# A routed-expert layer in a fused transformer kernel: weights applied as rows leave PSUM, and gathers that add into the residual

**Trace summary.** How to read it: one execution, slowest core, us unless ns; L and a number is a source line. 1 busy time by engine, 2 the same in 40 slices (tenths; PEclk the granted TensorE clock), 3 DMA queues, 4 the chain that set the end, 5 groups by cost and what they waited for, 6 DMA issues and landing times.

```text
span 1121.0 us, 22422 instructions
## 1 busy us (share of the span) xinstructions
PE 979.7 (87%) x7332; PEld 795.3 (71%) x7332; DVE 663.0 (59%) x1589; ACT 433.3 (39%) x900; POOL 335.2 (30%) x270
## 2 busy tenths in 40 slices
PE   7489989999389999999999999669799999785764
PEld 6368867887278888888888888635467777574533
DVE  0476636778754444444444444379689999455546
ACT  1145546675022222222222222135467777464214
POOL 0000000223452715157150600173155555031105
PEclk9799989999689999999999999979989999896977
DMA  7401135332365234142330000054201111300343
GB/s 280 154 38 47 54 110 174 111 102 81 108 170 198 69 122 156 44 156 66 128 142 29 30 30 25 29 159 148 82 19 43 43 43 43 110 2 33 104 154 111
DMA packets 68780, 104.85 MB, mean 94 GB/s; under 512 B 15093, under 2 KB 53717, under 8 KB 66365
## 3 DMA queue, kind: packets, MB, share of 16 engines
q1 hardware_dynamic: 51613, 54.97, 16.0%
q0 software_dynamic: 5904, 34.61, 8.7%
q10 hardware_dynamic: 11184, 14.20, 3.5%
HBM read 74.60 MB, written 30.41 MB: 94 GB/s over the span
## 4 chain that ended last, share of the span: by engine, by line
PE 77%; DVE 9%; DMA 5%; ACT 3%; issue 3%; POOL 1%; SPq 0%; DVEq 0%; POOLq 0%; ACTq 0%
PE psum L1783 21%; PE psum L1798 11%; PE psum L1633 6%; PE psum L1873 5%; PE psum L1898 4%; PE psum L1791 3%; PE psum L1911 3%; PE psum L1685 3%; PE psum L1699 2%; PE psum L1656 2%; DMA h_scratch<-wexp 1%; PE psum L1920 1%; PE psum L2011 1%; PE psum L1953 1%; PE psum L1927 1%
## 5 line engine op out<-in xcount | busy, mean ns | idle before, releaser
L1266 DVE TENSOR_TENSOR work<-work,psum 128x512 f32<-128x512 f32 x86 | 59.1, 688 | 213.6 <-ACT work L765 213.6
L1783 PE MATMUL psum<-w_high,xT_high 128*128 x344 | 138.7, 403 | 1.1 <-DVE xT_low L1260 1.1
L1783 PE MATMUL psum<-w_low,xT_high 128*128 x344 | 135.3, 393 | 0.0
L1783 PE MATMUL psum<-w_high,xT_low 128*128 x344 | 135.1, 393 | 0.0
L765 ACT ACTIVATE work<-psum 128x512 f32<-128x512 f32 x86 | 51.5, 599 | 206.8 <-PE psum L1783 206.8
L1798 PE MATMUL psum<-w_high,hidT_high 128*128 x344 | 103.4, 301 | 0.6 <-DVE hidT_low L1273 0.6
L1798 PE MATMUL psum<-w_low,hidT_high 128*128 x344 | 96.1, 279 | 0.0
L1798 PE MATMUL psum<-w_high,hidT_low 128*128 x344 | 95.9, 279 | 0.0
L558 POOL TENSOR_TENSOR w_low<-big,w_high 128x6144 fp32r<-128x6144 f32 x7 | 94.2, 13453 | 0.6
L556 POOL CAST w_high<-big 128x6144 fp32r<-128x6144 f32 x7 | 37.2, 5321 | 188.0 <-PE psum L1798 177.9
L1783 PEld LDWEIGHTS psum<-w_low,xT_high 128*128 128x128 f32 x344 | 65.0, 189 | 14.1
(11 more groups left out here) (292 smaller groups left out, 2274.2 us busy)
## 6 DMA issues: line engine op xcount, KB each, us to landing
big<-in_w_gu POOLq DMA_DIRECT2D x7, 2048.0 KB, 8.4
work<-v_scratch SPq DMA_DIRECT2D x32, 256.0 KB
big<-in_w_down POOLq DMA_DIRECT2D x7, 1024.0 KB, 10.7
work<-slot_in_scratch SPq DMA_DIRECT2D x43, 128.0 KB, 2.1
slot_out_scratch<-work ACTq DMA_DIRECT2D x43, 128.0 KB, 1.7
v_scratch<-work SPq DMA_DIRECT2D x18, 256.0 KB, 2.0
work<-in_rope SPq DMA_DIRECT2D x18, 192.0 KB, 2.4
work<-in_patches SPq DMA_DIRECT2D x4, 768.0 KB, 7.7
```

The source lines that it names most:

```text
L1266: nc.vector.tensor_tensor(hid[:, s, :], sil[:, s, :], psum[:, 2 * s + 1, :], ALU.mult).then_inc(S("hid_ready"), 1)
L1783: m = nc.tensor.matmul(psum[:, 2 * half + a, :], f32r(x_[:, s, k, :]), f32r(w_[:, ds(at + k * 2 * F + a * F + half * 512, 512)]), start=(k ...
```

**Starting point.**

| what | before |
|---|---|
| median of 3 runs | 1124.94 us (1121.96 to 1125.11) |
| the profiled execution, time | 1122.79 us |
| the profiled execution, span | 1121.0 us |
| TensorE busy with matmuls | 979.7 us (87%) |
| VectorE busy | 663.0 us (59%) |
| ScalarE busy | 433.3 us (39%) |
| GpSimd busy | 335.2 us (30%) |
| the 36 gathers (L570), busy | 34.6 us, from 723.2 to 769.7 |
| packets' bytes | 104.85 MB, mean 94 GB/s |

**Task.**

```python
h = h + _L0_attn_ref(_layernorm(h, axis=-1), ...)
h = h + _L0_ffn_ref(_layernorm(h, axis=-1), ...)
h = h + _L1_attn_ref(_layernorm(h, axis=-1), ...)
...
def _L0_ffn_ref(x, w_gate, w_gate_up, w_down):
    E, K = (8, 2)
    gate_logits = x @ w_gate
    gate_probs = jax.nn.softmax(gate_logits, axis=-1)
    topk_vals, topk_idx = jax.lax.top_k(gate_probs, K)
    masked = jnp.sum(jax.nn.one_hot(topk_idx, E, dtype=gate_probs.dtype) * topk_vals[..., None], axis=-2)
    denom = jnp.maximum(jnp.sum(masked, axis=-1, keepdims=True), EPS)
    gate_probs = masked / denom
    gu = jnp.einsum('bsd,edh->ebsh', x, w_gate_up)
    g, u = jnp.split(gu, 2, axis=-1)
    act = jax.nn.silu(g) * u
    expert_out = jnp.einsum('ebsf,efd->ebsd', act, w_down)
    return jnp.einsum('bse,ebsd->bsd', gate_probs, expert_out)
```

**Change tried.** Three things are done otherwise.

1. A row that is scattered to its expert carries its eight router logits and minus the half-sum of its two best ones, so that it is 265 floats wide where it was 256. In the expert loop ScalarE takes, for each slot tile, the tanh of the logit of the tile's expert plus that number, VectorE maps it to 0.5 + 0.5 tanh, which is the weight of the row, and ScalarE multiplies by it as the output leaves PSUM.
2. The gathers add into `h` in SBUF, by an indirect DMA with an add. The two slots of a row are sorted: the pass over the lower ones waits for the stores of the tiles of the first seven experts, the pass over the higher ones for those of all tiles that hold rows, by counts that VectorE puts in `ys_tab`.
3. `combine_tile` takes only the statistics. The scratch of outputs is filled with zeros early (5.6 MB), and some small steps of VectorE and ScalarE for the former weights (`gmix`, `gsum`, `gates`) go away.

```diff
+ROW = D + EXPERTS + 1
+XT_AT = 536
...
-        xs_d = dram("slot_in_scratch", [EXPERTS * REGION, D])
+        xs_d = dram("slot_in_scratch", [EXPERTS * REGION, ROW])
...
-        xn2_places = (*(work[:, 3948 + n * D:3948 + (n + 1) * D] for n in range(RING - 2)), xbuf[:, 0:D], xbuf[:, D:2 * D])
+        xn2_pairs = (*(view(work, 3948 + 2 * n * ROW, 2, ROW) for n in range(RING // 2 - 1)), view(xbuf, 0, 2, ROW))
+
+        def xn2_row(t):
+            return xn2_pairs[t % RING // 2][:, t % 2, :]
 
         def xn2(t):
-            return xn2_places[t % RING]
+            return xn2_row(t)[:, 0:D]
+
+        def row_logits(t):
+            return xn2_pairs[t % RING // 2][:, :, D:D + EXPERTS]
+
+        def row_mean(t):
+            return xn2_pairs[t % RING // 2][:, :, D + EXPERTS]
...
+        gate_of = view(work, 9760, SLOT_TILES)
...
+        SCATTERED = 32 * (TILES // RING)
+        LOW_ADDED = SCATTERED + 16 * (TILES // RING)
+        ADDED = LOW_ADDED + 16 * (TILES // RING)
...
-                sp.wait_ge(S("xsT_ps"), j + 1)
+                if j < 2:
+                    sp.wait_ge(S("xsT_ps"), j + 1)
+                else:
+                    sp.wait_ge(S("gate_tanh"), j - 1)
                 sp.dma_start(xsl[:, s, :], xs_d[ds(row, P), :]).then_inc(S(f"xsl_ld{s}"), 16)
...
-                    nc.gpsimd.indirect_dma_start(xs_d, bass.IndirectOffsetOnAxis(slot[:, t, k:k + 1], 0), xn2(t), None).then_inc(S(f"xs_st{t % RING}"), 16)
+                    nc.gpsimd.indirect_dma_start(xs_d, bass.IndirectOffsetOnAxis(slot[:, t, k:k + 1], 0), xn2_row(t), None).then_inc(S(f"xs_st{t % RING}"), 16)
...
             pool.wait_ge(S("h2_ld"), 32 * TILES)
-            for s in range(2):
-                pool.wait_ge(S(f"ys_st{s}"), 16 * ((SLOT_TILES + 1 - s) // 2 + 1))
-            for t in range(TILES):
-                if t >= RING:
-                    pool.wait_ge(S("combined"), t - RING + 1)
-                for k in range(2):
-                    nc.gpsimd.indirect_dma_start(yg[:, k, t, :], None, ys_d, bass.IndirectOffsetOnAxis(ys_slot[:, t, k:k + 1], 0)).then_inc(S(f"xs_st{t % RING}"), 16)
+            pool.wait_ge(S("dve_did"), DID["ys_tab_ready"])
+            for k in range(2):
+                for s in range(2):
+                    stored = pool.value_load(ys_tab[0:1, k, s:s + 1], min_val=16, max_val=16 * (SLOT_TILES // 2 + 2))
+                    pool.wait_ge(S(f"ys_st{s}"), stored)
+                    pool.sem_inc(S("passed"), 1)
+                for r in range(RING):
+                    pool.wait_ge(S(f"xs_st{r}"), LOW_ADDED if k else SCATTERED)
+                for t in range(TILES):
+                    nc.gpsimd.indirect_dma_start(h[:, t, :], None, ys_d, bass.IndirectOffsetOnAxis(ys_slot[:, t, k:k + 1], 0),
+                                                 compute_op=ALU.add).then_inc(S(f"xs_st{t // (TILES // RING)}"), 16)
...
+            act.dma_start(ys_d.rearrange("(t p) d -> p t d", p=P), zeros[:, 0:D].unsqueeze(1).to_broadcast([P, SLOT_TILES, D])).then_inc(S("zero_st"), 16)
...
-            act.wait_ge(S("dve_did"), DID["gmix_ready"])
-            nc.scalar.activation(gmix, gmix, ACT.Exp).then_inc(S("act_did"), 1)
...
+                expert = act.value_load(moe_tab[0:1, 0, j:j + 1], min_val=1, max_val=EXPERTS)
+                nc.scalar.activation(gate_of[:, j:j + 1], xsl[:, s, ds(expert + (D - 1), 1)], ACT.Tanh, bias=xsl[:, s, D + EXPERTS:ROW]).then_inc(S("gate_tanh"), 1)
...
                 act.wait_ge(S(f"ys_st{s}"), 16 * (i + 1))
-                nc.scalar.activation(yst[:, s, :], psum[:, 7, 0:D], ACT.Copy).then_inc(S("y_ready"), 1)
+                act.wait_ge(S("gate_ready"), j + 1)
+                nc.scalar.activation(yst[:, s, :], psum[:, 7, 0:D], ACT.Copy, scale=gate_of[:, j:j + 1]).then_inc(S("y_ready"), 1)
...
-                return nc.vector.tensor_copy(lg[:, t:t + n, :], psum[:, bank, at:at + n * EXPERTS].rearrange("p (t e) -> p t e", t=n))
+                logits = psum[:, bank, at:at + n * EXPERTS].rearrange("p (t e) -> p t e", t=n)
+                nc.vector.tensor_copy(row_logits(t), logits)
+                return nc.vector.tensor_scalar(lg[:, t:t + n, :], logits, 0.5, None, ALU.mult)
...
+                step(nc.vector.scalar_tensor_tensor(out=row_mean(t), in0=top2[:, rows, 0], scalar=-1.0, in1=top2[:, rows, 1], op0=ALU.mult, op1=ALU.subtract))
...
-            step(nc.vector.tensor_tensor(gmix, top2[:, :, 1], top2[:, :, 0], ALU.subtract))
-            dve.sem_inc(S("dve_did"), 1)
...
+            def halve_gate(j):
+                dve.wait_ge(S("gate_tanh"), j + 1)
+                nc.vector.tensor_scalar(gate_of[:, j:j + 1], gate_of[:, j:j + 1], 0.5, 0.5, ALU.mult, ALU.add).then_inc(S("gate_ready"), 1)
...
-            step(nc.vector.tensor_copy(ys_slot, slotf))
-            dve.sem_inc(S("dve_did"), 1)
-            dve.wait_ge(S("act_did"), EXP_GATES)
-            step(nc.vector.tensor_scalar(gsum, gmix, 1.0, None, ALU.add))
-            step(nc.vector.reciprocal(gates[:, :, 0], gsum))
-            step(nc.vector.tensor_tensor(gates[:, :, 1], gmix, gates[:, :, 0], ALU.mult))
+            step(nc.vector.tensor_tensor(ys_slot[:, :, 0], slotf[:, :, 0], slotf[:, :, 1], ALU.min))
+            step(nc.vector.tensor_tensor(ys_slot[:, :, 1], slotf[:, :, 0], slotf[:, :, 1], ALU.max))
             dve.sem_inc(S("dve_did"), 1)
             hidden(0, 0)
             hidden(1, 1)
+            step(nc.vector.tensor_copy(tiles_i, endf[:, EXPERTS - 2:EXPERTS]))
+            step(nc.vector.tensor_scalar(odd_i, tiles_i, 1, None, ALU.bitwise_and))
+            for s, sign in enumerate((ALU.add, ALU.subtract)):
+                step(nc.vector.tensor_tensor(ys_tab[:, :, s], tiles_i[0:1, :], odd_i[0:1, :], sign))
+                step(nc.vector.tensor_scalar(ys_tab[:, :, s], ys_tab[:, :, s], 8.0, 16.0, ALU.mult, ALU.add))
+            dve.sem_inc(S("dve_did"), 1)
...
             keep_hidT(0, 0)
+            halve_gate(0)
+            halve_gate(1)
...
                 hidden(2 * j + 1, 1)
+                if j + 1 < SLOT_TILES:
+                    halve_gate(j + 1)
                 keep_hidT(2 * j, 0)
...
-            def combine(t, k):
-                return nc.vector.scalar_tensor_tensor(out=h[:, t, :], in0=yg[:, k, t, :], scalar=gates[:, t, k:k + 1], in1=h[:, t, :],
-                                                      op0=ALU.mult, op1=ALU.add)
-
             def combine_tile(t):
-                dve.wait_ge(S(f"xs_st{t % RING}"), YG_FROM + 32 * (t // RING + 1))
-                for k in range(2):
-                    step(combine(t, k))
+                dve.wait_ge(S(f"xs_st{t // (TILES // RING)}"), ADDED)
                 nc.vector.bn_stats(st6[:, t, :], h[:, t, :]).then_inc(S("combined"), 1)
...
             combine_tile(0)
+            combine_tile(1)
+            stats1(0)
+            dve.wait_ge(S("dn_ps"), 2 * SLOT_TILES + 2)
             for s in range(2):
                 m = nc.vector.memset(vst1[:, s, :, DH1:V1], 1.0)
             step(m)
@@ -1332,8 +1361,6 @@
             step(nc.vector.tensor_copy(unit_mask.rearrange("p (u a h) -> p u a h", u=2, a=2), headmask.rearrange("p (a u h) -> p u a h", a=2, u=2)))
             dve.sem_inc(S("dve_did"), 1)
             dve.sem_inc(S("qkr_ready"), 2)
-            combine_tile(1)
-            stats1(0)
             combine_tile(2)
```

More of the change, by code:

```diff
@@ L103, in fusion_kernel @@
         h2_d = dram("h2_scratch", [ROWS, D])
-        tok_d = dram("tok_scratch", [ROWS, 4])
+        tok_d = dram("tok_scratch", [ROWS, 2])
         aof_d = dram("aof_scratch", [POS * HF, D])
@@ L122, in fusion_kernel @@
         ones = sb("ones", [P, P])
-        zeros = sb("zeros", [P, D])
-        minus16 = sb("minus16", [P, 1])
-        eps = sb("eps", [P, 1])
+        zeros = sb("zeros", [P, ROW])
+        fills = sb("fills", [P, 2])
+        minus16, eps = fills[:, 0:1], fills[:, 1:2]
         h = sb("h", [P, TILES, D])
@@ L132, in fusion_kernel @@
         wexp = sb("wexp", [P, 2 * EXPW])
-        xbuf = sb("xbuf", [P, 2 * D + 2 * D])
+        xbuf = sb("xbuf", [P, XT_AT + 2 * D])
         mv = sb("mv", [P, TILES, 2])
@@ L140, in fusion_kernel @@
         slot = sb("slot", [P, TILES, 2], i32)
-        tok = sb("tok", [P, TILES, 4])
-        work = sb("work", [P, 10024])
+        tok = sb("tok", [P, TILES, 2])
+        ys_tab = sb("ys_tab", [1, 2, 2], i32)
+        work = sb("work", [P, 10020])
         def f32r(x):
@@ L167, in fusion_kernel @@
         xn = view(xbuf, 0, 2, D)
-        xT = view(xbuf, 2 * D, 2, KC, P)
+        xT = view(xbuf, XT_AT, 2, KC, P)
         wqkv_sb = view(wqkv, 0, KC, 3 * INNER)
@@ L175, in fusion_kernel @@
         h0s = view(wexp, 6656, 2, D)
-        xTh = view(over("xT_high", "xbuf", 2 * D, 2 * D), 0, 2, KC, P)
+        xTh = view(over("xT_high", "xbuf", XT_AT, 2 * D), 0, 2, KC, P)
         x0Tl = view(over("x0T_low", "work", 4400, 2 * D), 0, 2, KC, P)
@@ L220, in fusion_kernel @@
         lastj = view(wqkv, MIX + E8 + 168, 1)
```

(45 more changed lines are left out.)

**Effect.** New time over old: 1.0213, so slower.

The change made the kernel slower: 1147.88 us (median of 4 runs, 1146.97 to 1148.13) against 1124.53 us (4 runs, 1121.96 to 1125.11), a ratio of 1.0213 with a 95% interval of 1.0198 to 1.0229. The profiled execution took 1148.13 us, its span is 1146.3 us. The forecast was 1114.5 us.

What follows compares the result with a forecast made beforehand. It took the kernel to be bound, where the change acts, by the empty passage between expert loop and next projection. The sum -12 -1.5 +1.2 +2, about -10 us, gave 1114.5 us, with a range of 1109 to 1121.

Steps and rivals of the forecast that it cites:

- the passage behind the expert loop: Between expert loop and next projection: with the gathers out of the chain, TensorE restarts near 724, 12 us earlier.
- the clock: TensorE's first matmuls after the passage, run at the low clock: perhaps 1.5 us more given back.
- 3 of costs: Added time in the sum: 1.2 us for small routing steps and 2 for the zero fill.
- The zero fill: The 5.6 MB fill beside the first attention's loads: may cost 1 to 3 us.
- a gather that adds: Behind the expert loop's last tiles: 18 gathers at 1.25 us each, 22.5 us, hidden under three expert tiles.
- The second pass: The higher expert's gathers wait only for the last tile holding rows; two or three repeated tiles still run and hide them.
- The multiplies taken from VectorE: In the projection behind the expert loop: gain little, as it runs at TensorE's and ScalarE's pace.
- The routing: Before the experts, VectorE's own chain: two small steps for each of the last three pairs add about 1.2 us.
- the strongest way to slower: In the expert loop: tanh swaps ScalarE's table twice a tile, 0.4 us showing in each of 43, 17 us, for 1131 us.

**Why the prediction was wrong.**

The forecast was 10 us faster, by 12 us from the passage behind the expert loop, 1.5 from the clock, and 3 of costs. The kernel became 23 us slower: 1147.88 us against 1124.53.

**The main cause is a term that the sum did not have.** The change adds six small VectorE steps that turn two tile counts into the table the gathers wait for, and puts them inside the expert loop, in front of the copies of the hidden rows on which TensorE waits. They were passed over as too small to price. In the trace one cast of two numbers took 5.29 us and one integer add 12.95 us, as they stood still until GpSimd's long cast and subtraction of the next expert's weights ended, and TensorE idled for 18.5 us and then ran at the lower clock for some microseconds (granted 0.50 from 360 to 364 us). With these steps alone moved up to where GpSimd rests, they took 0.17 and 0.15 us, and the kernel took 1126.71 us instead of 1147.88. With them alone added to the kernel before, its time rose from 1124.84 to 1141.70 us. So the six steps cost 21 us of a net loss of 23; the other gains and losses, told below, nearly cancel. What failed in the prediction is a cost put at nothing without a look at what GpSimd runs at that time.

The Trainium skill, "SBUF — State Buffer", section "Who interferes with whom", says that VectorE and GpSimd share a pair of SBUF ports under an exclusive lock, which a VectorE copy or cast in a two-port mode needs, and that a VectorE instruction with two SBUF inputs contends with a GpSimd instruction that reads SBUF. The traces agree: the two that stood still are a cast within SBUF and an add of two SBUF operands, while VectorE's multiplies and casts that read PSUM kept their 0.69 us (24 of each lay under GpSimd's casts and subtractions), and the halving of the weight, one number wide, took at most 0.15 us in all 43 tiles, twelve of which lay under them. That the ports are the reason is the Trainium skill's account; what the runs show is that the two steps last until GpSimd's instruction ends, and are short where GpSimd rests.

**The zero fill was mis-sized.** The forecast gave it 1 to 3 us. It is one transfer of 5,504 KB that takes 31.1 us to land, issued just ahead of the loads of the first images' values, which then landed after 10.34 us and not 6.23. With the table's steps out of the way, moving the fill into the projection, where the kernel before uses 0.07 of the DMA engines' time, took the kernel from 1126.71 to 1115.05 us: 11.7 us, of which one trace of each places 10.3 in and just ahead of the first attention.

**The passage behind the loop was sized rightly.** Forecast: TensorE restarts 12 us earlier against the end of the loop. Measured: its wait fell from 16.0 to 3.9 us. One step under it was wrong without a price: a gather that adds costs GpSimd 1.54 us, not 0.95, so that a pass takes 33 us (18 times 1.85) and not 22.5. The second pass started where the forecast had it, behind the store of the last tile that holds rows, number 41 of 43 (the store landed at 749.3 us, the first gather came at 750.96), but only five of its 18 gathers were issued before TensorE's last expert product ended at 760.2 us, and the others ran beside the projection. Only the first three tiles were needed by then, and VectorE waited 0.4 us for them. The multiplies taken from VectorE gained nothing in the projection, as forecast: from its first to its last transpose of rotated queries it took 61.3 us before and after.

**The clock gave next to nothing back.** 1.5 us were forecast because the pause is shorter. The first eight matmuls took 4.54 us behind 3.9 us of waiting as they had taken 4.55 behind 16.0; later ones take 2.82. From TensorE's restart to its second group of eight matmuls it was 6.40 us, and 6.65 before.

**The routing cost more than its VectorE steps.** Forecast 1.2 us. With the fill out of the way the first attention was 0.7 us longer than before the change and the routing up to the table of region ends 1.0, which is put down to the added steps there, and the stretch from the region ends to the first expert tile grew by 2.3 to 2.6 us besides: the rows there are 265 floats wide, and the pad stores by the SyncE queue landed after 4.4 us in the median instead of 2.3. Rows and stores were not tested apart. **In the expert loop** the strongest way to slower that the forecast named, a swap of ScalarE's table twice a tile, did not happen: the trace has one table load at the first tanh and one at the first silu, and none behind these until the loop has ended. Each tile takes 9.44 us of TensorE's time in place of 9.39 (from the starts of the same transpose, two by two), without idleness, about 2.1 us in all; what makes TensorE's products that much longer is open, as are the 2 us by which what lies behind the projection is shorter in all the changed kernels.

With the steps moved ahead of the first gating product and the fill moved into the projection the kernel takes 1115.05 us against 1124.84, 0.9918 of it (0.9890 to 0.9945). That this is about the 10 us of the forecast is in part luck. In its trace the passage gives 12.4 us, the first attention and the routing take 4.1 and the loop 2.3, and the stretches for which nothing was forecast give 4.0, half of it unexplained and half no larger than two traces of one kernel differ.

**What to carry to other kernels.**

Price each added instruction by where it stands in its engine's order and by what runs on the neighbour engine at that time, and not by its size: a VectorE cast or a two-operand SBUF step in front of work that TensorE waits for can cost up to the rest of GpSimd's current instruction (here 5.29 and 12.95 us). Place such bookkeeping where GpSimd rests. A large fill that nobody needs soon still competes with the next small load (10.34 us to its landing in place of 6.23); look in the busy time by stage for a stretch with a low DMA share, and issue it there.

**What the runs showed that was not expected.**

- Two kernels that differ in where one transfer is issued differed by 26 us in the median, and the one with the fill moved spread over 25 us from run to run. In the traces of both, the table's steps and GpSimd's cast start within a microsecond of each other; in one both long steps were caught, in the other one for 5.28 us. So a small move elsewhere can change how much such a stall costs; that it makes the whole spread is likely, but not shown.
- A pause of 3.9 us on TensorE was followed by the same slow first matmuls (4.54 us for eight) as one of 16.0 us.
- The gather with an add keeps GpSimd 1.54 us and lands after 4.1 us in the median; the plain one took 0.95 and 3.3.
- The fill landed after 31.1 us beside the attention's loads and after 19.1 us beside the projection.
